# Thirteen result groups kept in SBUF in place of eleven, in the space of the dynamic-DMA scratch

### Which function is being tuned?

```python
h = max(layernorm(x), 0)
x = x + attention(h, adj, Wq, Wk, Wv, Wo)      # 16 heads, bias 2*adj on the scores
h = max(layernorm(x), 0)                       # this x is "x1"
top1 = argmax(h.mean(axis=1) @ router_w + router_b)      # one of 4 experts per graph
out = adj @ (h @ expert_w[top1])
mean, var = moments of out over all graphs of one expert
y = (out - mean[top1]) * rsqrt(var[top1] + 1e-5) * gamma[top1] + beta[top1]
return x + max(y, 0)
```

### Which lines change?

The scratch that the compiler sets aside in SBUF for dynamic DMAs is set to 128 bytes. Two more groups of results (8 KB of each partition per group) stay on chip: `STORED` goes from 5 to 3 and `STAYED` from 11 to 13, and what lies behind the results moves up by 16 KB. The order of groups in the last stage begins at the first group that stays, so the group whose x1 is still in `x1_in` is now the thirteenth of that order instead of the eleventh; the list of places for x1 and the loads are set in order accordingly.

```diff
-WORK, SUMS, OUTS, SQUARE, ADJ, SMALL = 0, 24 * KB, 40 * KB, 128 * KB, 132 * KB, 134 * KB + 32
+WORK, SUMS, OUTS, SQUARE, ADJ, SMALL = 0, 24 * KB, 40 * KB, 144 * KB, 148 * KB, 150 * KB + 32
...
-    STORED = 5
+    STORED = 3
     STAYED = GROUPS - STORED
...
     x1_places = ([h2[:]] + [z[:].bitcast(F32).rearrange("p g c n -> p g (c n)") for z in (z_hi, z_lo)]
-                 + [ew_hi[:, e].bitcast(F32) for e in range(E)] + [ew_lo[:, e].bitcast(F32) for e in range(E - 1)]
-                 + [x1_in[:], ew_lo[:, E - 1].bitcast(F32), sums[:, 1]])
+                 + [ew_hi[:, e].bitcast(F32) for e in range(E)] + [ew_lo[:, e].bitcast(F32) for e in range(E)]
+                 + [sums[:, 1], x1_in[:]])
...
-            for q in range(BY_GRAPH, X1_PLACES - 1):
+            for q in range(BY_GRAPH, X1_PLACES - 2):
                 load_x1(q)
             sp.wait_ge(sums_transposed, 2 * E)
-            load_x1(X1_PLACES - 1)
+            load_x1(X1_PLACES - 2)
...
-    nc = bacc.Bacc("TRN2", target_bir_lowering=False, num_devices=1)
+    nc = bacc.Bacc("TRN2", target_bir_lowering=False, num_devices=1, dynamic_dma_scratch_size=128)
```

### Where does the old version spend its time?

The page is one execution under the profiler, slowest core; times in us unless marked ns, Lnnn a source line. Parts: engine busy times, 40 slices in busy tenths (PEclk is TensorE's granted clock), DMA queues, the critical chain, the costliest instruction groups (busy, mean ns, idle before and its releaser), DMA issues.

```text
span 1437.6 us, 38008 instructions
## 1 busy us (share of the span) xinstructions
PE 1392.1 (97%) x11138; PEld 1242.5 (86%) x11139; DVE 1125.4 (78%) x2697; ACT 1010.9 (70%) x3153; POOL 444.7 (31%) x532
## 2 busy tenths in 40 slices
PE   7899999999999999999999999999988999999896
PEld 6898899999989998898999998999977888888785
DVE  4777788887778887787777877887788777777696
ACT  4677777777777777777777777777786665665496
POOL 0232232332323323223323232233333544444200
PEclk9999999999999999999999999999989999999999
DMA  6966655556666666655566666666543432222799
GB/s 191 262 153 144 159 142 135 135 138 154 153 151 159 153 151 148 142 135 135 135 152 153 153 156 152 155 150 142 151 122 127 161 130 92 89 75 79 271 405 358
DMA packets 141992, 228.26 MB, mean 159 GB/s; under 512 B 18548, under 2 KB 34932, under 8 KB 141940
## 3 DMA queue, kind: packets, MB, share of 16 engines
q1 hardware_dynamic: 133540, 211.12, 56.8%
q10 hardware_dynamic: 8400, 16.52, 3.1%
HBM read 88.10 MB, written 38.80 MB: 88 GB/s over the span
## 4 chain that ended last, share of the span: by engine, by line
PE 76%; SPq 9%; DMA 4%; issue 3%; ACT 3%; DVE 2%; ACTq 1%; POOL 1%; DVEq 0%; POOLq 0%
PE bank L51 39%; PE out_ps L51 12%; SPq L286 8%; PE probT_ps L474 6%; PE scores_ps L467 5%; DMA stack<-qk 3%; PE o_ps L483 3%; PE z_even_ps L1017 2%; PE z_odd_ps L1017 2%; PE bank L524 1%; PE out_ps L1089 1%; ACT prob L342 1%; PE z_even_ps L1081 1%; ACT sums L856 1%; PE router_ps L1027 1%
## 5 line engine op out<-in xcount | busy, mean ns | idle before, releaser
L51 PE MATMUL bank<-w_hi 128*128 128x256 f32 (+1 forms) x2560 | 563.0, 312 | 8.1 <-ACT v L366 5.9
L302 POOL TENSOR_TENSOR prob<-prob,norm 128x512 f32<-128x512 f32 x256 | 266.6, 1041 | 738.9 <-DVE norm L417 738.9
L342 ACT ACTIVATE prob<-logits,neg_max 128x128 f32<-128x128 f32 x1024 | 398.0, 393 | 81.4 <-DVE neg_max L406 81.4
L51 PEld LDWEIGHTS bank<-w_hi 128*128 128x128 f32 x2560 | 416.4, 192 | 41.6 <-issue 13.8
L51 PE MATMUL bank<-w_hi,w_lo 128*128 128x256 f32 x1024 | 291.3, 284 | 0.0
L401 DVE SCALAR_TENSOR_TENSOR logits<-scores_ps,adj 128x512 f32<-128x512 f32 x256 | 176.7, 690 | 101.2 <-PE scores_ps L467 97.6
L349 ACT ACTIVATE probT<-probT_ps 128x512 f32<-128x512 f32 x256 | 153.0, 597 | 100.9 <-PE probT_ps L474 96.5
L51 PEld LDWEIGHTS bank<-w_hi,w_lo 128*128 128x128 f32 x1024 | 196.9, 192 | 0.0
L342 ACT ACTIVATION_READ_ACCUMULATOR prob<-logits,neg_max 128x1 f32 x1024 | 194.2, 190 | 0.0
L406 DVE TENSOR_REDUCE neg_max<-logits 128x4 f32<-128x512 f32 x256 | 175.7, 686 | 8.7
L409 DVE TENSOR_REDUCE abs_max<-logits 128x4 f32<-128x512 f32 x256 | 173.1, 676 | 0.0
(11 more groups left out here) (147 smaller groups left out, 2295.9 us busy)
## 6 DMA issues: line engine op xcount, KB each, us to landing
stack<-qk SPq DMA_DIRECT2D x762, 128.0 KB, 2.6
x_in<-in_x SPq DMA_DIRECT2D x32, 512.0 KB, 4.5
x_res<-in_x SPq DMA_DIRECT2D x64, 256.0 KB, 2.8
x_dram<-x_res SPq DMA_DIRECT2D x64, 256.0 KB, 2.8
x_in<-x_dram SPq DMA_DIRECT2D x32, 512.0 KB, 3.7
y<-outs ACTq DMA_DIRECT2D x15, 1024.0 KB, 14.1
out_dram<-outs SPq DMA_DIRECT2D x20, 256.0 KB, 2.1
outs<-out_dram SPq DMA_DIRECT2D x5, 1024.0 KB, 12.0
```

Source lines behind the costliest of these rows:

```text
L51: last = nc.tensor.matmul(out, a, b, start=(n == 0), stop=(n == len(terms) - 1))
L302: nc.gpsimd.tensor_tensor(prob[:, slot], prob[:, slot], norm[:, slot].unsqueeze(2).to_broadcast([N, R, N]), ALU.mult).then_inc(normed, 1)
L342: last = nc.scalar.activation(prob[:, slot, r], logits[:, slot, r], ACT.Exp, bias=neg_max[:, slot, r:r + 1], accum_out=row_sum[:, slot, r: ...
```

### What were the times without the change?

| | us |
|---|---|
| median of three runs | 1441.63 |
| lowest and highest | 1438.88, 1443.36 |
| span of the profiled execution, its own time | 1437.6 |
| TensorE busy (matmul) | 1392.1 |
| VectorE busy | 1125.4 |
| ScalarE busy | 1010.9 |
| GpSimd busy | 444.7 |

### What did the forecast say?

The prediction took full DMA engines at about 404 GB/s to bound the last stage from 1350 to 1430 us. Two reloads fewer gave 1441.6 - 5.2 = 1436.4 us, range 1433.0 to 1440.0.

### Faster or slower?

The kernel needs nearly the same time, 0.33% less.

The changed kernel takes 1436.32 us, the median of 19 runs (1431.29 to 1442.63); the kernel before, in 19 runs beside it, 1441.64 us. The ratio is 0.9967, with a 95% interval of 0.9955 to 0.9979: faster by 5.3 us. The time from run to run spreads by several microseconds, most of it in the stages ahead of the change: in the two profiled executions the attention layer's last store of x1 is issued at 1097.4 us before and at 1100.4 us after, and their spans are 1437.6 and 1436.7 us. So the traces are compared within the last stage, not by their spans.

The account below looks back on a forecast made before the run.

Parts of the forecast that it names:

- The bytes of the last stage: Last stage, DMA full: two reloads fewer, 2.1 MB at 404 GB/s, were to take 5.2 us off.
- The compute side agrees: End of the last stage: without late holds the last group's compute ends 5.0 us earlier, same store tail behind it.
- late holds: Last three groups, y stores 1409.26 to 1426.43 us: 17.17 us, 5.0 more than three times 4.05, needing late loads.
- The 4.05 us for a group: Last stage: compute time claimed for one group, the distance of two y stores while nothing holds it.
- The smaller scratch only shifts addresses: Whole kernel: the smaller scratch was to move addresses only, with no engine's work changed.
- The stores in the expert stage: Earlier stage, bound by TensorE's matmuls without a gap: saving two groups' stores was claimed to be worth nothing.
- The way to no gain: Last stage: earlier loads crowd y stores, ScalarE is held at store issue, about 1441 us; within 0.3% had chance 0.28.

### Why was the prediction right in its time and not in all of its steps?

**The bytes of the last stage: the main cause; their 5.2 us are not confirmed.** The prediction took 5.2 us for the two reloads that go (2.1 MB at 404 GB/s, over a stretch in which DMA was full). When 2.1 MB of loads were put back into the changed kernel, with the other reloads waiting for the y stores of before, it went from 1429.59 to 1433.37 us on the same chip (ratios to the kernel before 0.9961 and 0.9990): the loads of the last stage are the main cause, with 3.8 us, about three quarters of the gain. The spread of these runs leaves room for some 2 to 6 us, so 5.2 is not excluded. The waits alone, without the bytes, cost the change 1.6 us by ratio (0.9978 against 0.9967), which is not clear of noise; so how the 3.8 us split between the bytes and their later issue is open. With seven groups stored in place of five, 2.1 MB more, the kernel was 4.7 us slower (ratio 1.0033; 2.7 to 6.9 us).

**"The compute side agrees", the same 5.0 us with the same tail: this step failed.** The prediction read 5.0 us of late holds from one trace, and let compute end 5.0 us earlier with the same tail of stores behind it. In the first pair of traces the 64 adds that make y shrank from 71.1 to 68.8 us, and the tail, from the last add to the end, from 8.1 to 6.1; in a second pair the adds shrank from 72.0 to 68.2 us and the tail from 5.5 to 4.2. So compute gained 2.3 and 3.8 us, and the tail was not the same. Three readings behind the 5.0 us did not hold:
- The 4.05 us for a group are one distance of two y stores; the eleven distances up to 1409.26 us average 4.24. That leaves 4.5 us of late holds and not 5.0.
- The late groups did not wait for loads: no wait in that trace ends with one. Two store issues on ScalarE took 2.54 and 1.44 us in place of 0.39, and in the last group ScalarE's register loads (each graph's expert number, from SBUF) took 0.54 to 0.68 us in place of 0.30.
- The store holds are gone in the change (0.38 us) and come back when the loads are put back (2.36 and 1.41 us). But a second trace of the kernel before has none (0.41 us at most late in the stage), and its 64 adds take 72.0 us, longer still. They are one way in which that kernel loses its time, not what the bytes are worth.

After the change something else binds: DMA falls from 403 to 304 and 235 GB/s in the last ten microseconds of compute, the chain of waits runs through ScalarE's activations, and its last two distances from group to group are 4.64 and 5.14 us, against 4.2 where nothing holds a group. That the bytes are therefore worth less than their rate fits these traces, but no run shows it.

**"The smaller scratch only shifts addresses": wrong, by 1 to 2.6 us.** The kernel before with the new addresses alone had a ratio of 0.9982 (0.9970 to 0.9995). The default scratch leaves every buffer that x1 is loaded into 128 bytes past a multiple of 256; with 128 bytes of scratch they start on one. In the ten microseconds up to the first y store (to the nearest windows of 5 us), in which x1 is loaded, the four traces with the old start show 385 to 390 GB/s, and the seven with the new one 403 to 410. A scratch 128 bytes smaller than the default, and nothing else, gave the higher rate and a ratio of 0.9993 (0.9983 to 1.0002), some 1.0 us. So the start is shown to make the difference of rate in that stretch; that all of the 0.9982 is the start, is not shown. The Trainium skill, page "DMA: Bandwidth & Descriptors", section "How a descriptor splits into AXI transactions", says that a descriptor which does not start at a multiple of 256 bytes begins its first transaction at the boundary below, and that the unused bytes, which are fetched, still cost beats. By its count (beats of 32 bytes) a 2 KB piece that starts 128 bytes past would need 68 beats for 64, an estimate of 6% more, if what it says of bytes fetched holds for the side that is written, where the offset lies here. The trace agrees in size for that stretch: the 2 KB packets took 88 ns on average before and 84 after. It does not agree just ahead of it: from 1351 to 1353 us packets into buffers with the old start took 84 ns too, at 409 GB/s. So the offset does not cost this everywhere, and what decides it is open.

**The total came out partly by luck.** The forecast was 1436.4 us, the time 1436.32. The new addresses, counted as nothing, gave 1.0 to 2.6 us. If the two add, the loads gave 2.7 to 4.3 of the 5.3 us, where 5.2 were counted; the intervals are too wide to say by how much the two errors cancel.

**The stores in the expert stage, counted as nothing: nothing shows against it.** With the loads put back, the changed kernel still saves eight stores of 256 KB there and runs at 0.9990, no lower than the kernels with new addresses alone.

**The way to no gain did not happen.** The fear was that loads issued some ten microseconds earlier would hold ScalarE at its store issue. In both traces of the change no issue after the first was longer than 0.40 us; a y store landed in 10.8 and 11.0 us, against 14.1 and 11.1 in the two traces before. With the three reloads and the last x1 loads held back to the y stores that they waited for before, the kernel ran at 0.9978 (0.9961 to 0.9994): more than half of the gain is there without the earlier issue; whether that adds something (1.6 us by the two ratios) is not settled.

**What stays open.** Cutting two reloads to a row each out of the kernel before gave no gain (1.0001, 0.9987 to 1.0015), though DMA fell to 227 GB/s and the tail was 5.9 us: its 64 adds took 72.8 us. It is the one run that speaks against the bytes; at the new addresses the same cut gave 0.9970. The trace of the first, like the others with slow groups in the middle of the stage, shows ScalarE and VectorE at long register loads: 27.2 us on ScalarE over the stage, up to 1.59 us for one, against 21.9 us in the first trace of the kernel before. In the kernel before, run again, five groups lost 3.9 us together against 4.2 us each, and the loads took 26.2 us. That these loads are what slows compute is read from the traces and not shown by a run, and what makes them long was not found. The loop has little room for them: a group that nothing holds takes about 4.2 us in every trace.

### What carries over to other kernels?

Where a stretch's DMA engines are full, bytes taken away can be worth their rate, but only until the next engine's pace binds; read that pace from groups that nothing holds, and expect part of the gain in the drain after the last compute. A hold seen in one trace may be missing in the next of the same kernel: take a second trace before a price is put on it. Look at the start address of buffers that DMA fills, modulo 256, whenever an allocation ahead of them changes size: here 128 bytes moved the rate of 2 KB pieces by 5% in one stretch. A change that frees memory by moving everything else should be timed once with the move alone.

### What did the runs show of the hardware that was not expected?

In the ten microseconds up to the first y store (to the nearest windows of 5 us), loads from DRAM into SBUF in pieces of 2 KB ran at 385 to 390 GB/s into buffers 128 bytes past a multiple of 256 and at 403 to 410 GB/s into buffers on one, at a DMA share of 1.04 to 1.05 in all. With the old start they ran at 409 GB/s from 1351 to 1353 us, just ahead, and from 1370 to 1425 us, with y stores beside them, the kernel before moved 401 to 408 GB/s.

A y store's issue on ScalarE, 0.38 us as a rule, took 2.36 to 2.69 us at its longest in the three traces in which a y store landed 13.8 to 14.1 us after its issue (the median), 1.25 us at most where it landed in 13.0, and 0.97 us at most in the seven where it landed in 7.4 to 11.2.

A register load of one number from SBUF (TENSOR_LOAD) took 0.27 us at least and about 0.30 in the median on ScalarE, but up to 1.61 us there and 2.04 on VectorE. The stages with the longest adds are those in which the 64 loads of ScalarE took longest together (24.4 to 27.3 us, against 19.8 to 22.8).
